# Inverse softmax sums of the first attention by logarithm, exponential and a Newton step

### What does this kernel compute?

```python
dots = jnp.einsum('bhnd,bhmd->bhnm', q, k) * scale
attn = jax.nn.softmax(dots, axis=-1)
out = jnp.einsum('bhnm,bhmd->bhnd', attn, v)
out = jnp.transpose(out, (0, 2, 1, 3)).reshape(b, n, HEADS * DIM_HEAD)
out = out @ w_out + b_out
```

### What was edited?

In the first attention the sums are no longer turned. ScalarE writes the logarithm of the sums and then the exponential of its negative to `inverse`, an approximate inverse r. VectorE forms s·r in the PSUM bank of the sums s, then (s·r − 2)·r in the same bank, and multiplies the output by that and by −1. The bank of the sums is held until this last product. GpSimd adds all four heads in one instruction of 128x2048 instead of four of 128x512. Some positions in `WHEN[0]` are other ones. The second attention does what it did.

```diff
 WHEN = (
-    dict(project=(-0.11, 0.70), maxima=(0.98, 1.84), rows=(1.95, 1.95), probs=(2.25, 3.17), last=(3.25, 3.37),
-         mix=(3.94, 4.55), out=(4.53, 5.01), ahead=(-2.31, -0.79), finish=(4.91, 4.91), settle=(5.57, 5.86)),
+    dict(project=(-0.092, 0.718), maxima=(1.027, 1.840), rows=(1.950, 1.950), probs=(2.294, 3.170),
+         last=(3.312, 3.312), mix=(3.940, 3.954), out=(4.530, 5.010), ahead=(-2.284, -0.764),
+         finish=(4.910, 4.910), settle=(5.570, 5.860)),
...
-            queue("mix", (l, n), 5, 5, n)
+            queue("mix", (l, n), 5 if l else 4, 5 if l else 4, n)
...
     def mix(self, l, n):
-        dn, turned, back = ("dn", l, n), ("turned", l, n), ("back", l, n)
-        if l == 0:
-            self.other.give(dn)
+        for _ in range(TILES_B if l else 3):
             yield
-            self.other.take(turned)
-            yield
-            self.other.give(turned)
-            yield
-            self.other.take(back)
-            yield
-            self.other.give(back)
-            yield
-        else:
-            for _ in range(TILES_B):
-                yield
-            self.other.give(dn)
-            yield
+        self.other.give(("dn", l, n))
+        yield
...
-            def mix(l, n):
-                if l:
-                    return
-                columns = [inverse[n % 2][:, t * P:(t + 1) * P] for t in range(TILES_B)]
-                yield
-                pe.wait_ge(*read(("dn", l, n)))
-                bk, done = place(("turned", l, n))
-                turn(bk, columns).then_inc(done, 1)
-                yield
-                yield
-                pe.wait_ge(spread, n + 1)
-                bk, done = place(("back", l, n))
-                turn(bk, columns).then_inc(done, 1)
-                yield
...
             def mix(l, n):
                 if l:
                     return
-                r = inverse[n % 2]
-                key = ("dn", l, n)
+                near, key = inverse[n % 2], ("dn", l, n)
                 if n >= 2:
-                    act.wait_ge(*written(("back", l, n - 2)))
+                    act.wait_ge(*divided(l, n - 2))
                 act.wait_ge(*written(key))
-                S_.activation(r, psum[:, bank[key], :], ACT.Copy).then_inc(released[bank[key]], 1)
-                yield
-                yield
-                act.wait_ge(*written(("turned", l, n)))
-                act.wait_ge(*read(("turned", l, n)))
-                S_.activation(r.rearrange("p (t h w) -> p t h w", t=TILES_B, h=HEADS[l]),
-                              recips[n % 2][:, :, :].unsqueeze(3).to_broadcast([P, TILES_B, HEADS[l], WIDTH[l]]),
-                              ACT.Copy).then_inc(spread, 1)
+                if n == 0 or n + 2 >= N_GROUPS:
+                    S_.preload_act_table_set("natural_log_exp_and_others")
+                S_.activation(near, psum[:, bank[key], :], ACT.Ln).then_inc(logged, 1)
+                act.wait_ge(logged, n + 1)
+                S_.activation(near, near, ACT.Exp, scale=-1.0).then_inc(inverse_near, 1)
                 yield
...
             def mix(l, n):
                 b, g = divmod(n, GROUPS)
                 i, key = n % 2, ("dn", l, n)
+                dn = psum[:, bank[key], :]
                 if l == 0:
-                    turned = ("turned", l, n)
                     yield
+                    dve.wait_ge(inverse_near, n + 1)
+                    done = tick(V_.tensor_tensor(dn, dn, inverse[i], ALU.mult))
                     yield
-                    if n >= 2:
-                        dve.wait_ge(spread, n - 1)
-                    dve.wait_ge(*written(turned))
-                    give(V_.reciprocal(recips[i][:, :, :], psum[:, bank[turned], :].rearrange(
-                        "p (t h w) -> p t h w", t=TILES_B, h=HEADS[l])[:, :, :, 0]), turned)
-                    yield
+                    dve.wait_ge(*done)
+                    done = tick(V_.scalar_tensor_tensor(out=dn, in0=dn, scalar=2.0, in1=inverse[i],
+                                                        op0=ALU.subtract, op1=ALU.mult))
                     yield
...
                 dve.wait_ge(*read(("o", l, n)))
+                dve.wait_ge(*done)
                 if l == 0:
-                    back = ("back", l, n)
-                    dve.wait_ge(*written(back))
-                    give(V_.tensor_tensor(mixed[l][:, g, :], weighted[l][i], psum[:, bank[back], :], ALU.mult), back)
+                    give(V_.scalar_tensor_tensor(out=mixed[l][:, g, :], in0=weighted[l][i], scalar=-1.0, in1=dn,
+                                                 op0=ALU.mult, op1=ALU.mult), key)
...
-                        for h in range(heads):
+                        parts = (slice(0, heads),) if l == 0 else tuple(slice(h, h + 1) for h in range(heads))
+                        for h in parts:
                             ins = G_.tensor_tensor(to[:, h, :], old[:, h, :], prob[l][tile % N_PROB[l]][:, h, :], ALU.add)
```

More of the change, by code:

```diff
@@ L34 @@
 WHEN = (
-    dict(project=(-0.11, 0.70), maxima=(0.98, 1.84), rows=(1.95, 1.95), probs=(2.25, 3.17), last=(3.25, 3.37),
-         mix=(3.94, 4.55), out=(4.53, 5.01), ahead=(-2.31, -0.79), finish=(4.91, 4.91), settle=(5.57, 5.86)),
-    dict(rows=(1.82, 1.82), queries=(0.75, 0.75), keys=(0.80, 0.80), values=(1.01, 1.01), maxima=(1.04, 1.48),
-         probs=(3.03, 3.47), last=(3.43, 4.05), sums=(4.38, 4.38), mix=(4.38, 4.83), out=(4.93, 4.97),
-         ahead=(-1.52, 0.45), route=(5.03, 10.53), ranks=(9.80, 10.86), keep=(10.00, 10.00)))
+    dict(project=(-0.092, 0.718), maxima=(1.027, 1.840), rows=(1.950, 1.950), probs=(2.294, 3.170),
+         last=(3.312, 3.312), mix=(3.940, 3.954), out=(4.530, 5.010), ahead=(-2.284, -0.764),
+         finish=(4.910, 4.910), settle=(5.570, 5.860)),
+    dict(rows=(1.820, 1.820), queries=(0.750, 0.750), keys=(0.800, 0.800), values=(1.010, 1.010),
+         maxima=(1.040, 1.480), probs=(3.030, 3.470), last=(3.430, 4.050), sums=(4.380, 4.380), mix=(4.380, 4.830),
+         out=(4.930, 4.970), ahead=(-1.520, 0.450), route=(5.030, 10.530), ranks=(9.800, 10.860),
+         keep=(10.000, 10.000)))
 EXPERT_ROUNDS = 1.6
@@ L499, in build @@
         ml = [sb(f"ml{i}", [16, P], f32r) for i in range(2)]
-        recips = [sb(f"recips{i}", [P, TILES_B, 4]) for i in range(2)]
         y = sb("y", [P, TILES_B, DIM])
@@ L636, in build @@
         max_high = sem("max_high")
-        spread = sem("spread")
+        logged, inverse_near = sem("logged"), sem("inverse_near")
         logits_exp = sem("logits_exp")
@@ L746, in divided @@
         def divided(l, n):
-            return read(("dn" if l else "back", l, n))
+            return read(("dn", l, n))
         def last_of_slot(n_slots, slot):
@@ L1137, in _ @@
             play(order, dict(prepare0=prepare0, route=route, ahead=ahead, compute0=compute0, project=project,
-                             maxima=maxima, rows=rows_of_maxima, probs=probabilities, last=last_tiles, sums=sums_of, mix=mix,
+                             maxima=maxima, rows=rows_of_maxima, probs=probabilities, last=last_tiles, sums=sums_of,
                              out=project_out, fold=fold, experts1=experts1))
@@ L1642, in mix @@
                 dve.wait_ge(*read(("o", l, n)))
+                dve.wait_ge(*done)
                 if l == 0:
-                    back = ("back", l, n)
-                    dve.wait_ge(*written(back))
-                    give(V_.tensor_tensor(mixed[l][:, g, :], weighted[l][i], psum[:, bank[back], :], ALU.mult), back)
-                else:
-                    dve.wait_ge(*done)
-                    give(V_.tensor_tensor(mixed[l][:, g, :], weighted[l][i], psum[:, bank[key], :], ALU.mult), key)
+                    give(V_.scalar_tensor_tensor(out=mixed[l][:, g, :], in0=weighted[l][i], scalar=-1.0, in1=dn,
+                                                 op0=ALU.mult, op1=ALU.mult), key)
+                else:
+                    give(V_.tensor_tensor(mixed[l][:, g, :], weighted[l][i], dn, ALU.mult), key)
                 yield
```

### What does the profiler show before the change?

The page is one execution under the profiler, slowest core; times in us unless marked ns, Lnnn a source line. Parts: engine busy times, 40 slices in busy tenths (PEclk is TensorE's granted clock), DMA queues, the critical chain, the costliest instruction groups (busy, mean ns, idle before and its releaser), DMA issues. The chain is left out here.

```text
span 3025.9 us, 50008 instructions
## 1 busy us (share of the span) xinstructions
PE 2770.4 (92%) x17716; PEld 1938.1 (64%) x17716; DVE 2107.9 (70%) x4508; ACT 1731.9 (57%) x3340; POOL 1752.1 (58%) x1540
## 2 busy tenths in 40 slices
PE   7999999999999999989994787999999999999376
PEld 6995565656656565648883674666666666665276
DVE  5667777777777777666776435877877778777632
ACT  5665777776776767676772343544544545445142
POOL 0004989898898989891110573555555555555067
PEclk9999999999999999989996798999999999999588
DMA  3015444444544545420002331000000000000033
GB/s 101 1 58 129 119 117 117 115 114 109 130 106 113 123 106 131 105 71 5 23 15 67 72 60 33 2 5 5 9 5 6 5 9 5 5 6 9 28 84 50
DMA packets 146695, 179.65 MB, mean 59 GB/s; under 512 B 31571, under 2 KB 76176, under 8 KB 145936
## 3 DMA queue, kind: packets, MB, share of 16 engines
q1 hardware_dynamic: 132368, 165.72, 21.7%
q0 software_dynamic: 14080, 10.73, 2.7%
HBM read 56.51 MB, written 17.72 MB: 25 GB/s over the span
## 5 line engine op out<-in xcount | busy, mean ns | idle before, releaser
L1982 POOL TENSOR_TENSOR arena<-arena 128x512 f32<-128x512 f32 x1152 | 1447.0, 1284 | 565.7 <-ACT arena L1325 450.8
L1605 DVE TENSOR_REDUCE top<-psum 128x1 f32<-128x512 f32 x1536 | 974.6, 677 | 196.0 <-PE psum L917 123.6
L1325 ACT ACTIVATE arena<-psum 128x512 f32<-128x512 f32 x1536 | 840.8, 600 | 240.7 <-PE psum L917 141.3
L909 PE MATMUL psum<-stack 96*128 96x512 f32 (+1 forms) x2048 | 627.5, 426 | 16.5 <-ACT arena L1325 9.3
L960 PE MATMUL psum<-arena,values 128*32 128x512 f32 (+1 forms) x3072 | 477.6, 597 | 3.4 <-ACT arena L1325 3.4
L909 PEld LDWEIGHTS psum<-stack 96*128 96x128 f32 (+1 forms) x2048 | 344.0, 191 | 198.1 <-DVE top L1605 87.7
L960 PEld LDWEIGHTS psum<-arena,values 128*32 128x32 f32 (+1 forms) x3072 | 134.0, 119 | 290.0 <-issue 284.8
L917 PE MATMUL psum<-stack 64*128 64x512 f32 x2048 | 292.5, 399 | 11.8 <-DVE top L1605 5.6
L1951 POOL TENSOR_SCALAR rstd<-mv 128x4 f32<-128x4 f32 x56 | 13.0, 233 | 480.0 <-DVE mv L1466 478.1
L1636 DVE RECIPROCAL psum<-psum 128x128 f32<-128x128 f32 x256 | 228.5, 934 | 25.3 <-PE psum L999 25.3
L917 PEld LDWEIGHTS psum<-stack 64*128 64x128 f32 x2048 | 200.4, 184 | 59.0 <-issue 26.0
(11 more groups left out here) (189 smaller groups left out, 3895.3 us busy)
## 6 DMA issues: line engine op xcount, KB each, us to landing
stack<-halves SPq DMA_DIRECT2D x768, 128.0 KB, 2.3
qk_ring<-qk_split SPq DMA_DIRECT2D x64, 256.0 KB, 2.9
v_ring<-v_split SPq DMA_DIRECT2D x32, 256.0 KB, 3.0
tokens<-xn SPq DMA_DIRECT2D x16, 256.0 KB, 2.4
arena<-in_wg SPq DMA_DIRECT2D x16, 256.0 KB
arena<-in_wu SPq DMA_DIRECT2D x16, 256.0 KB
arena<-in_wd SPq DMA_DIRECT2D x16, 256.0 KB
wqkv<-in_w_qkv SPq DMA_DIRECT2D x2, 1536.0 KB, 9.5
```

What stands on the lines that cost most here:

```text
L909: return T_.matmul(bk, st[0:k, side, h, cols], st[0:k, 1 - side, h, :], start=True, stop=True)
L1325: S_.activation(prob[l][tile % N_PROB[l]][:, h, :], psum[:, bank[key], :], ACT.Exp, scale=scale).then_inc(released[bank[key]], 1)
L1605: give(V_.reduce_max(top[i][:, column:column + 1], psum[:, bank[key], :], AX.X), key)
L1982: ins = G_.tensor_tensor(to[:, h, :], old[:, h, :], prob[l][tile % N_PROB[l]][:, h, :], ALU.add)
```

### How fast was the old version?

| | before |
|---|---|
| time, median of 3 runs | 3015.39 us (3015.31 to 3015.74) |
| span of the profiled execution | 3025.9 us |
| TensorE busy | 2770.4 us, 92% |
| VectorE busy | 2107.9 us, 70% |
| ScalarE busy | 1731.9 us, 57% |
| GpSimd busy | 1752.1 us, 58% |

### What happened to the run time?

Run time stayed within half a per cent, down by 0.32%.

The changed kernel takes 3007.47 us (median of six runs, 3005.57 to 3008.08) against 3015.6 us of the kernel before, a ratio of 0.9968 (0.9957 to 0.9979): 6 to 13 us faster. Its profiled execution has a span of 3005.5 us and a time of 3008.01 us. That span is 20.4 us shorter than the 3025.9 us of the kernel before, more than the times differ, since the profile of the kernel before is of a longer execution than its median: some 10 of the 20 us lie outside the first attention (from its last turning of the row maxima to the first one of the second attention 510.0 against 506.6 us, and behind the last one of all 247.9 against 241.8).

A forecast was written before the change was run, and what follows sets the result against it. TensorE was taken to bound the first attention; removing two turnings frees 0.72 us a group, 46 us in all, of which half was taken as lost and 23 us kept: 2992 us, 2965 to 3020 in 8 of 10 cases.

The forecast's parts named there:

- TensorE bounds the stage: First attention: TensorE, busy 595.76 of 600 us, sets the pace, so work taken from it is gross gain.
- The turnings are worth 0.72 us a group, 46 us in all: TensorE, first attention: two turnings of the inverse sums at 0.36 us each are removed per group of four heads.
- Logarithm and exponential cost what copy and spread did: ScalarE, first attention: gives up a copy and a spread (629 ns) for two functions of the same size, about nothing.
- two Newton passes of about 691 ns: VectorE, first attention: two 128x512 passes in PSUM, about 691 ns each, replace a 247 ns reciprocal.
- GpSimd's merged adds bring little: First attention: twelve adds of 1285 ns become three about four times as long; 15.0 us a group stays, or slightly less.
- the second limit: GpSimd in the first attention, at 15.0 us a group or slightly less, becomes the next limit after TensorE.
- Half of the gain kept, 0.36 us a group, 23 us in all: First attention: half the 46 us is lost as VectorE, waiting for ScalarE, delays its maxima and scores find no free bank.
- a bunching: Sums' chain through final product runs close together, at 3.94 to 3.95 of a round, formerly spread over 0.6 of one.
- The way to the other side: VectorE waits 1.2 us a group for ScalarE, plus 1.1 own work; TensorE runs dry: 31 us added, 3046 us; slower 0.17.
- VectorE's 1.1 us more a group: First attention: VectorE's added work on 12.9 us a group, 14.0 in all, still under 16.6.

### Why was the prediction right in direction and wrong in size?

*Main cause.* Taking the turnings away was worth 0.72 us of TensorE a group, 46 us in all, and 8 us were measured. The largest part of the missing 38 that the runs account for is TensorE's wait, at the first probability score of a group, for the DMA that brings the low parts of the row maxima. The new positions had put that score ahead of the last product of the group before with the values. With that one position set back the kernel took 2995.8 us instead of 3007.5, and a group within a batch 15.75 us instead of 16.00. Leaving out the two Newton passes besides gave 2989.9 us. So these two edits account for some 18 of the 38 us; the other 20 have no cause shown.

*TensorE bounds the stage: right.* With six of the eight transposes left out of the kernel before, a group within a batch fell by 0.48 of the 0.54 us, and the time by some 20 us of 35. So even there over a third of the work taken out did not come back as time.

*The turnings are worth 0.72 us a group, 46 us in all: right as work, not as time.* Between starts of matmuls, 500 to 900 us, a score took 0.276 us before the change and 0.293 after. Times 32 scores a group, that is 0.54 us given back at the scores. With the last product with the values set first it was 0.283. It was 0.283 as well in the kernel before with six of the eight transposes left out, so that last step from 0.276, some 0.2 us a group, is not owed to the new chain of the sums.

*Logarithm and exponential cost what copy and spread did; two Newton passes of about 691 ns: right.* They took 598 and 631 ns, and 696 and 699.

*GpSimd's merged adds bring little: right.* They are 0.55 us shorter for each four heads. Yet alone they gave 3019.1 us beside 3017.8 of the kernel before, and taken out of the changed kernel 3009.5. The prediction called GpSimd the second limit; these runs show no limit there.

*Half of the gain kept, 0.36 us a group, 23 us in all: this is the step that failed.* 8 us were measured, 0.13 us a group when divided by 64; the loss, put at 23 us, was 38. The half was a guess. It laid the loss on VectorE standing for ScalarE and so delaying the maxima. In the changed kernel TensorE's weight loads waited less for the maxima than before, 11.4 us against 27.2 in 400. What the prediction passed over was the diff's other half. It read the new positions of the sums' chain as a bunching and did not ask what the others reorder: 3.25 to 3.312 for the last product against 2.25 to 2.294 for the next group's scores exchanges two pieces of TensorE's queue. The two Newton passes have a share in the same wait, because VectorE makes the low parts of the row maxima behind them, some 0.3 us later than it could: with the passes left out (the exponential then written to PSUM) and the position as changed, the kernel took 2996.9 us. Either remedy alone thus returns 11 to 12 us. With the position set back the gain is 21 us, close to the 23 of the prediction, but that is luck, as the half had no source.

*The way to the other side: right as a mechanism.* With the positions of before for everything but the sums' chain the kernel took 3037.0 us, 20 us slower than the kernel before, with a weight load of TensorE waiting 1.11 us for the maxima behind VectorE's chain and its matmuls 0.79 us a group; the prediction gave 3046 for it. The new positions avoid that and so are worth 30 us, what the position of the last product loses already taken off.

*VectorE's 1.1 us more a group:* once the position is set back, leaving out the Newton passes saves 6 us more, and nothing within a batch (15.75 and 15.74 us a group). Some 3 of the 6 us are, in the two profiles, TensorE's clock: at the turn of a batch it waits 1.2 us, and in some batches its granted clock is then 0.50 for 3.4 us, which makes one distance 18.5 us instead of 17.0, in four of eight batches with the passes and in two without. No run shows that the passes bring this on.

*What stays open:* without the Newton passes and with the position set back, the first attention is 31 us shorter than in the kernel before (from the first to the last turning of the maxima 1051.8 us against 1082.9), and the work taken out was 46, so some 15 us of the stage are unassigned. With the position alone set back, the longest wait of TensorE's loads on another engine is for ScalarE's exponentials, 39.5 us in 400. No run took that one away.

### What carries over to other kernels?

With queues of fixed order a position is part of the work: list which neighbours in a queue it exchanges, and for each ask whether what now goes first waits for a longer chain (here a DMA of some 2 us) than what it passed. Work that needs nothing new belongs in front of work that waits for a transfer. A cheaper piece on the busiest engine brings its time only if the chain that ends in the next piece is shortened or hidden as well; look at the waits of that engine's loads after the change, by releaser, before crediting or blaming the engine whose busy time grew.

### What did the runs show of the hardware?

An element-wise product of VectorE with both inputs in SBUF (128x512, fp32) took 669 ns with GpSimd idle; over its 64 instances in one kernel, 53 of them begun under one of GpSimd's 4.6 us adds over SBUF, the median was 4185 ns and the longest 4483. Those 53 ended about 0.55 us after the running add did. The final product of the changed kernel, with one input in PSUM, took 684 ns beside the same adds. Without a Newton step the kernel took 3211.4 us with the inverse read from SBUF and 2996.9 us with it read from PSUM. The Trainium skill, page "SBUF — State Buffer", section "SBUF: two separate sides", says that VectorE instructions with two SBUF inputs and GpSimd share a port pair as an exclusive lock that is held for the whole instruction; the trace agrees. An inference, which no run tested: merging GpSimd's adds into 4.6 us instructions lengthens what such a VectorE instruction can stand for, and holding the sums in PSUM keeps the changed kernel clear of it.

GpSimd's add has a fixed part: 1285 ns for 512 elements a partition and 4590 ns for 2048 give 2.15 ns an element and about 183 ns an instruction (worked out from the two).

TensorE's granted clock fell behind some short waits: behind a wait of 1.2 us it was 0.50 for 3.4 us (the level of 1.2 GHz) in one batch, and 1.00 (2.4 GHz) behind the same wait in the next. At the lower level the three projection matmuls after it took 0.63 us each, at the higher 0.39 to 0.40, and the whole stretch from group to group was 1.5 us longer. Such stretches alone can move a time by a few us, as much as some of the differences told here.
